# Layer 0's partial sums read out of PSUM by two reductions of eight query tiles in place of four of four

**Profile.** The page is one execution under the profiler, slowest core; times in us unless marked ns, Lnnn a source line. Parts: engine busy times, 40 slices in busy tenths (PEclk is TensorE's granted clock), DMA queues, the critical chain, the costliest instruction groups (busy, mean ns, idle before and its releaser), DMA issues. The chain is left out here.

```text
span 1109.5 us, 32007 instructions
## 1 busy us (share of the span) xinstructions
PE 1050.6 (95%) x14072; PEld 1019.5 (92%) x14072; DVE 942.3 (85%) x1122; ACT 808.9 (73%) x738; POOL 71.5 (6%) x94
## 2 busy tenths in 40 slices
PE   7997899999999999998899989999999999999797
PEld 7987899999999999998799879999999999999685
DVE  4767999999999999997687758898898988986666
ACT  3875999999999999990233358696876967862453
POOL 1100000000000001000012220000000000000000
PEclk7998999999999999998899999999999999999999
DMA  8944111111111111100122210110001100000412
GB/s 334 330 173 159 40 41 40 41 40 40 41 40 57 60 42 40 40 4 30 57 78 78 75 42 1 39 40 1 40 1 40 39 2 39 5 36 20 152 58 95
DMA packets 21567, 70.18 MB, mean 63 GB/s; under 512 B 2880, under 2 KB 3264, under 8 KB 16448
## 3 DMA queue, kind: packets, MB, share of 16 engines
q1 hardware_dynamic: 21440, 68.23, 17.0%
HBM read 59.64 MB, written 8.59 MB: 61 GB/s over the span
## 5 line engine op out<-in xcount | busy, mean ns | idle before, releaser
L586 PE MATMUL ps<-a0parts,a0t_buf 128*128 128x99 bf16 (+1 forms) x4096 | 403.4, 213 | 14.3 <-DVE sums L397 11.5
L586 PEld LDWEIGHTS ps<-a0parts,a0t_buf 128*128 128x128 fp8e4 x4096 | 379.5, 96 | 16.9 <-issue 16.4
L247 ACT ACTIVATE a0t_buf<-s,a0shift 128x2048 int8<-128x2048 f32 x206 | 392.2, 1989 | 3.2 <-ACT a0shift L230 2.3
L586 PE MATMUL ps<-a1parts,a1t_buf 128*128 128x195 bf16 x2048 | 362.0, 250 | 3.0 <-issue 3.0
L587 PE MATMUL ps<-a1parts,a1u_buf 128*128 128x195 bf16 x2048 | 362.0, 249 | 0.0
L587 PE MATMUL ps<-a0parts,a0u_buf 128*128 128x99 bf16 x3584 | 332.1, 207 | 0.0
L587 PEld LDWEIGHTS ps<-a0parts,a0u_buf 128*128 128x128 fp8e4 x3584 | 329.9, 96 | 0.0
L247 ACT ACTIVATE a1t_buf<-s,a1shift 128x1024 int8<-128x1024 f32 x253 | 264.7, 1134 | 1.3 <-ACT a1shift L233 1.2
L586 PEld LDWEIGHTS ps<-a1parts,a1t_buf 128*128 128x128 fp8e4 x2048 | 197.0, 96 | 3.4 <-issue 3.4
L587 PEld LDWEIGHTS ps<-a1parts,a1u_buf 128*128 128x128 fp8e4 x2048 | 196.8, 96 | 0.0
L368 DVE TENSOR_TENSOR a0t_buf<-a0t_buf,mask 128x2048 uint16<-128x2048 uint16 x128 | 155.2, 1213 | 3.2 <-issue 0.9
(11 more groups left out here) (183 smaller groups left out, 1326.0 us busy)
## 6 DMA issues: line engine op xcount, KB each, us to landing
s<-s_rows SPq DMA_DIRECT2D x22, 1024.0 KB, 4.9
t_adj<-in_adj_t SPq DMA_DIRECT2D x16, 1024.0 KB, 6.4
t_xs<-in_x SPq DMA_DIRECT2D x16, 256.0 KB, 3.8
m_xs<-in_x SPq DMA_DIRECT2D x16, 256.0 KB, 2.7
x<-m_xs SPq DMA_DIRECT2D x16, 256.0 KB, 2.0
mask<-x SPq DMA_DIRECT2D x4, 1024.0 KB, 9.0
out<-mask SPq DMA_DIRECT2D x8, 512.0 KB, 2.8
t_wt<-in_wt_seq SPq DMA_DIRECT2D x1, 1024.0 KB, 6.7
```

The lines of the kernel that those rows point to most:

```text
L247: act.activation(t_buf[:, half, jt, :].bitcast(i8), s1[:, b, half * QN:(half + 1) * QN], ACT.Sign if mean is not None else ACT.Identity, b ...
L586: nc.tensor.matmul(out_t, t_tile, t_values, start=(jt == 0 and first_in_bank), stop=False)
```

**Old kernel.**

- median of 3 runs: 1113.38 us (1111.2 to 1116.99)
- profiled execution: 1111.26 us, span 1109.5 us
- TensorE busy in the span: 1050.6 us (95%)
- VectorE busy in the span: 942.3 us (85%)
- ScalarE busy in the span: 808.9 us (73%)
- of 78 us within layer 0 (260 to 338 us): TensorE, VectorE, ScalarE: 75.69, 77.05, 77.43 us
- TensorE's granted clock there: 1.00 of full
- L397, the reductions of `drain`, both layers: 96 of them, 115.3 us

**Reference program.**

```python
def _L0_gnn_ref(x, adj, W_seq, a1, a2, W_out, b_out):
    seq = (x @ W_seq).reshape(N, H, DH)                    # N=2048, H=16, DH=32
    score1 = jnp.einsum('nhd,d->hn', seq, a1)
    score2 = jnp.einsum('nhd,d->hn', seq, a2)
    scores = score1[:, :, None] + score2[:, None, :]
    scores = jax.nn.leaky_relu(scores, negative_slope=ALPHA)
    scores = scores + (1.0 - adj)[None, :, :] * MASK_VAL
    attn = jax.nn.softmax(scores, axis=-1)
    hidden = jnp.einsum('hij,jhd->ihd', attn, seq).reshape(N, D_IN)
    hidden = hidden @ W_out + b_out
    return jax.nn.elu(hidden)

h = jnp.maximum(_layernorm(x, axis=-1), 0.0)
x = x + _L0_gnn_ref(h, adj, ...)
h = jnp.maximum(_layernorm(x, axis=-1), 0.0)
x = x + _L1_gnn_ref(h, adj, ...)
```

**Patch.** For layer 0, `WIDE = 2`: one reduction takes two groups (eight query tiles, four banks), waits for the later of the two groups, and frees both with one increment of 2. A head then has two reductions in place of four. The tail of the layer, which drains the last head in two halves, has one reduction for each half. The same edit raises a count by one, `weighted_before`, on which VectorE waits within its own preparation of the next head's values; the last of these waits now covers the negation that comes just ahead of it. Layer 1 keeps `WIDE = 1`.

```diff
--- before.py
+++ after.py
@@ -85,6 +85,7 @@
     PIECES = len(CUTS) - 1
     SPLIT_AT = ((), (), (), (0,), (), (1,), (2,), (3,)) if mean is None else ((), (), (), (), (), (0,), (1,), (2, 3))
     STEPS = 4 if mean is None else 3
+    WIDE = 2 if mean is None else 1
     psum = ps[:, :, :].rearrange("p b c -> p (b c)")
 
     def own_rank(jt, chunks):
@@ -137,7 +138,7 @@
 
         if isinstance(h, int) and h == 1 or mean is not None:
             return WEIGHT_STEPS * (h + PIECES - 1)
-        return WEIGHT_STEPS * (PIECES - 1) + (WEIGHT_STEPS - 1) * h + 1
+        return WEIGHT_STEPS * (PIECES - 1) + (WEIGHT_STEPS - 1) * h + 2
 
     def loaded_count(m, b):
 
@@ -385,7 +386,7 @@
 
             def drain(u, half, g, with_mean=False):
 
-                dve.wait_ge(group_done, NG * u + g + 1 + NG * UNITS)
+                dve.wait_ge(group_done, NG * u + g + WIDE + NG * UNITS)
                 if with_mean:
                     dve.wait_ge(mean_made, 1)
                     dve.wait_ge(shifted, 3)
@@ -394,10 +395,10 @@
                                           ps[:, 4 * g:4 * g + 4, 2 * W3:2 * W3 + D]).then_inc(mean_ready, 1)
                     dve.wait_ge(mean_ready, g + 1)
                 it = half * QT + 4 * g
-                nc.vector.tensor_reduce(sums[:, it:it + 4, :].rearrange("p k (m d) -> p k m d", m=2),
-                                        psum[:, 4 * g * TW:4 * (g + 1) * TW].rearrange("p (k w) -> p k w", w=TW)
+                nc.vector.tensor_reduce(sums[:, it:it + 4 * WIDE, :].rearrange("p k (m d) -> p k m d", m=2),
+                                        psum[:, 4 * g * TW:4 * (g + WIDE) * TW].rearrange("p (k w) -> p k w", w=TW)
                                         [:, :, 0:2 * W3].rearrange("p k (m c d) -> p k m d c", c=3, d=D1),
-                                        AX.X, ALU.add).then_inc(group_free, 1)
+                                        AX.X, ALU.add).then_inc(group_free, WIDE)
 
             def normalise(m, b, steps=range(4), part=None):
 
@@ -491,7 +492,7 @@
                         elu(*head_before)
                     if c == 1 and not first_unit:
                         u = 2 * UNITS * m + UNITS * b + half - 1
-                        for g in range(NG):
+                        for g in range(0, NG, WIDE):
                             drain(u, (half - 1) % UNITS, g, mean is not None and first and b == 1 and half == 0)
                     if mean is not None and not after and n == 6:
                         normalise(m, b, part=0)
@@ -521,8 +522,7 @@
                 head(PAIRS - 1, b, last=True)
             if mean is None:
                 for part in range(2):
-                    for group in range(2 * part, 2 * part + 2):
-                        drain(H - 1, 0, group)
+                    drain(H - 1, 0, 2 * part)
                     normalise(PAIRS - 1, 1, part=part)
             else:
                 elu(PAIRS - 1, 1, part=0)
```

**Predicted.** VectorE was taken to set the pace in layer 0's heads, TensorE second. Plus 1.5 + 0.8 + 0.6, less any VectorE gain, made about plus 2.5 us; forecast 1115.5 us, 1111.0 to 1121.0 in 8 of 10.

**Effect.** Slower: a run takes 0.81% more time than it did.

The kernel became slower: 1121.31 us median against 1113.38 us, a ratio of 1.0081 with a 95% interval of 1.0057 to 1.0105. That is 0.3 us over the top of the predicted range (1121.0 us), and clear of the noise. (The ratios in this document are those on record with the runs; dividing one median by the other gives 1.0071 here.)

What follows compares the result with a forecast made beforehand.

Steps and rivals of the forecast that it cites:

- the price of the corrected count: In layer 0's heads: VectorE's wait on its own result costs some 0.12 us a head, about cancelling its gain.
- The reductions' own gain: Layer 0's heads: two wide reductions take 3.54 us against four in 3.64 us, gaining VectorE 0.1 us a head.
- this chain: Head boundaries: group 1 ends 0.3 us before its reduction, or nothing after latency; allowed 0.1 us a head, 1.5 over 15.
- TensorE's idle time (0.84 us): At every head of layer 0, TensorE was said to idle 0.84 us until the first reduction frees a group.
- Freeing TensorE later: TensorE's first product comes 2.07 us after the reductions' start, not 1.24; the 0.83 us shift is paid once.
- strongest way to slower: TensorE's later start returns as a VectorE wait at every boundary: 15 x 0.83 = 12 us, giving 1126 us; no separate chance.
- 0.8 + 0.6: Layer 0's tail: 0.83 us of shift, plus some 0.6 us as its first reduction waits for two groups.

**Why the prediction was wrong.**

**The main cause.** The change was slower mainly because of its smaller edit, the corrected count, and not of the wide reductions that it was made for. This edit raised by one the count on which VectorE waits at the end of its preparation of a head's values, so that VectorE now stands still until its own last instruction, a negation of 0.26 us, has ended, and only then goes on to the next head's work. With that count alone changed in the kernel before, the time went from 1110.76 to 1121.78 us (ratio 1.0086), about as much as with the full change (1.0081). The instruction behind the negation started 0.77 us after the negation's start instead of 0.17 us, and 1.12 instead of 0.43 us at the edge of VectorE's loop: 0.6 to 0.7 us a head on the engine that sets the pace in layer 0. When the negation itself raised the signal that TensorE needs, with no wait on VectorE, the 0.77 us went back to 0.17 us and the time with the wide reductions to 1116.49 us. Of the 10.5 us that the full change added within layer 0, 6.3 us lie in the 13 heads between the second and the last boundary (a boundary is where VectorE reduces a head's sums), where the wide reductions alone added nothing: they are the stall, less the 0.12 us a head that the wide reductions save. The other 4.2 us, 2.7 at the first boundary and 1.5 at the layer's tail (the reductions of its last head), are the wide reductions' own, and stood there without the count too (2.7 and 1.5).

**The step that failed: the price of the corrected count.** The prediction put it at 0.12 us a head, from the gap between the last reduction of a head and the multiplication that needs its result, and so let it cancel against the reductions' gain of 0.1 us. It cost 0.61 us a head, five times that. Two reasons why the gap that was read is a bad measure are likely from the code and the trace, though no run tests them apart. There the waiting instruction comes behind 3.6 us of reductions, and only the hand-over at their end is seen; a negation of 0.26 us is too short to hide as much behind it. And what follows here is a wait, an increment for TensorE, and then the waits of the next head, some on values that the loop computes: the stall was 0.60 and 0.69 us in the loop, but 0.49 us where VectorE leaves the loop and 0.33 us behind it. That the rest of the stall goes into working through these, is an inference from this pattern; that removing the wait and the increment removes the whole stall, is measured.

**The trace of before had a better price.** For the first two heads VectorE waits in this way in the old kernel already, since their count was exact (L283 is the negation, L368 the mask behind it):

```profile
97.23 0.27 DVE L283 TENSOR_SCALAR a0parts<-a0parts 128x198 f32<-128x198 f32 x1
97.72 1.23 DVE L368 TENSOR_TENSOR a0t_buf<-a0t_buf,mask 128x2048 uint16<-128x2048 uint16 x1 [0.22 <-DVE a0parts L283]
...
125.76 0.26 DVE L283 TENSOR_SCALAR a0parts<-a0parts 128x198 f32<-128x198 f32 x1
126.33 1.23 DVE L368 TENSOR_TENSOR a0t_buf<-a0t_buf,mask 128x2048 uint16<-128x2048 uint16 x1 [0.31 <-DVE a0parts L283]
```

That is 0.49 and 0.57 us from start to start, 0.32 and 0.40 us over the 0.17 us of most other heads: about three times the price that was used, from the same pair of instructions. The Trainium skill, in "VectorE: DVE Perf Modes", section "The DRAIN you can't avoid", says of eight copies in a chain that a semaphore after each costs nothing over one after the last (13.88 us both ways). This case's traces show otherwise for a wait of the engine on its own short instruction with an increment and further waits behind it: 0.60 us a head in the loop.

**The reductions' own gain: right in size, without effect alone.** The prediction gave VectorE 0.1 us a head for two wide reductions in place of four. Two reductions took 3.52 us where four took 3.64 us (predicted 3.54). With the wide reductions alone the 13 heads took 336.12 us, the same as before: the chain through TensorE then sets the pace (free the banks, multiply the head, end the second group, reduce). VectorE waited 0.21 us for it at every second head; with the negation as the signal, it waited about 0.2 us at every head of the loop, and the 13 heads took 335.95 us, hardly less. The prediction saw this chain and allowed 0.1 us a head for it, 1.5 us in all, beside the gain; the net was 0. It read TensorE's idle time (0.84 us) at one head; at every second head it was 0.62 us before. In the full change VectorE is slower by its stall, doesn't wait for TensorE in these heads, and keeps the 0.12 us: 26.34 us a head against 26.46 with the count alone.

**Freeing TensorE later: a shift paid once, as predicted, but mis-sized.** A wide reduction gives TensorE its first banks later, and the prediction took this as a shift that is paid once; its strongest way to slower was 12 us, if VectorE had to wait for it at every head. TensorE started 2.06 us after the reductions' start (predicted 2.07, 1.24 before) and did not cost VectorE that difference at each head, so the 12 us did not come true; that the measured time lies towards them has another cause, the stall. The tail cost 1.5 us (predicted 0.8 + 0.6). What was missed is the first boundary, for which the sum had no term of its own: VectorE waited 2.24 us there for TensorE's second group, none before. TensorE had idled 2.88 us there before and 3.70 us after, and its granted clock stayed lower for longer behind it. The windows of that stretch before (from and to, us, then busy us and instructions of TensorE's products, its weight loads, VectorE, ScalarE and GpSimd, then the granted clock, DMA share and GB/s):

```profile
132.00:134.00 2.00, 2.00 (x17) 1.85 (x18) 2.00 (x3) 2.00 (x2) 1.06 (x2) 0.50 0.00 0
134.00:136.00 2.00, 2.00 (x23) 1.88 (x21) 1.97 (x3) 2.00 (x2) 0.00 (x0) 0.65 0.00 0
136.00:138.00 2.00, 2.00 (x34) 2.00 (x31) 2.00 (x4) 2.00 (x2) 0.00 (x0) 1.00 0.00 0
```

and after, where the work is 1.3 us earlier:

```profile
132.00:134.00 2.00, 2.00 (x19) 1.85 (x17) 1.97 (x3) 2.00 (x2) 0.00 (x0) 0.50 0.00 0
134.00:136.00 2.00, 2.00 (x19) 1.85 (x17) 2.00 (x3) 2.00 (x2) 0.00 (x0) 0.50 0.00 0
136.00:138.00 2.00, 2.00 (x23) 1.89 (x21) 2.00 (x5) 2.00 (x2) 0.00 (x0) 0.66 0.00 0
```

At a granted clock of 0.50, the level of 1.2 GHz, TensorE got through 17 to 19 products in 2 us, and through 34 in the first window at 1.00, that of 2.4 GHz (some of them narrower). Behind the shorter idle the clock came back within the window from 134 us, behind the longer one within the window from 136 us, though TensorE had started 0.5 us earlier (131.48 against 131.97 us). In the run where the negation gave the signal, TensorE idled 3.30 us, the clock came back in the window from 134 us, and VectorE still waited 1.75 us: the boundary took 1.6 us more than before without the longer spell at the lower clock. The other 1.1 of the 2.7 us go with the longer idle and that spell, which no run separates.

**The sum.** The prediction added 1.5 us in the heads, 0.8 and 0.6 at the tail, 2.9 in all, took it as about 2.5 for VectorE's gain, and forecast 2.1 us over the median before. From layer 0's first reduction to its end the count alone added 8.5 us (393.40 to 401.87) and the wide reductions alone 4.3 us (397.65); together they added 10.5 us, 2.2 less than the two. The difference is the reductions' 0.12 us a head, which counts only where VectorE sets the pace (1.6 us over 13 heads), and the stall of the first boundary (0.5 us), which vanishes in the wait for TensorE. That the wide reductions alone came out 1.4 us from the predicted 2.9 is partly luck, as two errors offset each other: the heads cost 0 and not 1.5 us, and the first boundary 2.7 us.

**What to carry to other kernels.**

A wait of an engine on its own last short instruction should be priced at the place where it stands, with all that has to be issued behind it, and on the engine that sets the pace it is paid every time; where another engine needs the signal, let the instruction itself raise it. When two instructions become one wider one, the gain can be small (0.06 us for each pair here), while their consumer is released later by about the length of one (0.8 us here): look for the chain through the consumer, and look at the first and the last round apart from the steady ones. A diff's smallest line may be the costliest: price each edit on its own, and look in the old trace for a place where the same pair of instructions already does what the edit brings.

**What was not expected of the hardware.**

A wait of VectorE on its own instruction of 0.26 us, with an increment behind it, delayed the next instruction by 0.60 us within a loop, by 0.69 us at its edge, and by 0.49 and 0.33 us at its exit and behind it. The profile names this idle time by what came last by its records: in the run with the count alone some of the stalls of 0.86 us are put down to a comparison of ScalarE, with the same length as those put down to the negation, so the length and the place told more than the name.
